# Issuing a feed-forward weight load together with its matmuls in a recurrent block

### Which function is being tuned?

```python
def _L0_attn_ref(x, ...):
    xp = x @ in_proj_w.T + in_proj_b
    x1, x2 = jnp.split(xp, 2, axis=-1)
    u = conv(x1) + conv_b            # 4 taps along the sequence, per channel
    u = silu(u)
    dA = jnp.exp(dt[:, None] * A)
    dB = dt[:, None] * B_param
    def step(h, u_t):                # 16 states per channel
        h = dA * h + dB * u_t[..., None]
        return h, jnp.einsum('bdn,dn->bd', h, C_param)
    ...
    return (ys * silu(x2)) @ out_proj_w.T + out_proj_b

def _L0_ffn_ref(x, w_gate, w_up, w_down):
    gate = jnp.einsum('bsd,hd->bsh', x, wg)
    up = jnp.einsum('bsd,hd->bsh', x, wu)
    h = jax.nn.silu(gate) * up
    return jnp.einsum('bsh,dh->bsd', h, wd)

xn = _layernorm(x)
x = x + _L0_attn_ref(xn, ...) * _silu(_L0_ffn_ref(xn, ...))
```

### What does the change do?

The load of a unit and its matmuls become one step. In a block the three units now stand ahead of scan 0, behind the two projection loads, and after scans 6 and 12; each load is issued where its matmuls are. The pending product of the two halves of a hidden slab (flush_hm, on VectorE) stays in front of the unit. In the output stage load and matmuls alternate unit by unit, where two loads were issued ahead of the loop.

```diff
-        f1_pending = []
-
-        def emit_f1_load(u):
-            if f1_idx[0] >= len(f1_units):
-                return
-            mh, hi = f1_units[f1_idx[0]]
-            f1_idx[0] += 1
-            wnm, act = (("wgr", AF.Silu) if hi == 0 else ("wur", AF.Identity))
-            h = ws_f1.emit(dr[wnm][mh], extra_load_waits=f1_load_extra[0])
-            f1_load_extra[0] = []
-            f1_pending.append((mh, hi, act, h))
-
-        def emit_f1_mms(u, cb):
-            flush_hm()
-            if not f1_pending:
-                return
-            mh, hi, act, (slot, ts, ev_t, wst) = f1_pending.pop(0)
-            if True:
+        def emit_f1(u, cb, count):
+            for _ in range(count):
+                flush_hm()
+                if f1_idx[0] >= len(f1_units):
+                    return
+                mh, hi = f1_units[f1_idx[0]]
+                f1_idx[0] += 1
                 sl = mh % 2
+                wnm, act = (("wgr", AF.Silu) if hi == 0 else ("wur", AF.Identity))
+                slot, ts, ev_t, wst = ws_f1.emit(
+                    dr[wnm][mh], extra_load_waits=f1_load_extra[0])
+                f1_load_extra[0] = []
                 lastm = None
                 for p in range(2):
                     idx, fr = rot.acquire()
...
         for i in range(NI):
-            emit_f1_load(u)
             if i + 1 < NI:
                 emit_ip_slabs(i + 1)
+            emit_f1(u, 0, 1)
             for n in range(NST):
...
-                if n in (1, 6, 12):
-                    emit_f1_mms(u, 0)
-                if n in (5, 11):
-                    emit_f1_load(u)
                 if n % 2 == 1 and n <= 11 and i + 1 < NI:
                     emit_ip_piece(i + 1, n // 2)
                 if n == 9 and i + 1 < NI:
                     emit_conv(i + 1)
+                if n in (6, 12):
+                    emit_f1(u, 0, 1)
...
-        while f1_pending:
-            emit_f1_mms(u, 0)
-        flush_hm()
+        emit_f1(u, 0, 99)
...
-                emit_f1_load(u)
-                emit_f1_load(u)
-                while f1_pending or f1_idx[0] < len(f1_units):
-                    emit_f1_mms(u, 1)
-                    emit_f1_load(u)
-                flush_hm()
+                emit_f1(u, 1, 99)
```

### What does the profiler show before the change?

One profiled execution on the slowest core, in us unless ns is written; L12 is line 12 of the kernel. 1 busy time (PEld: TensorE's weight loads), 2 busy tenths in 40 slices (PEclk: granted clock), 3 DMA queues, 4 the chain that ended last, 5 costly groups with the idle time before them and its releaser, 6 DMA issues.

```text
span 3976.8 us, 31950 instructions; the slowest of 8 cores (3961.3 to 3976.8 us)
## 1 busy us (share of the span) xinstructions
PE 2688.9 (68%) x10752; PEld 1080.0 (27%) x10752; DVE 2579.2 (65%) x1507; ACT 773.7 (19%) x1159; POOL 169.2 (4%) x324
## 2 busy tenths in 40 slices
PE   2666666666666487788726666666666664877886
PEld 1222222222222133333312222222222221333333
DVE  2899999999999801000128999999999997010001
ACT  6211111111111011231161111111111110112311
POOL 0000000000000000010000000000000000001100
PEclk9888878887888689899958888788888886998999
DMA  3111111101111253644331111111111102436433
GB/s 98 23 26 24 19 29 22 24 19 30 21 24 19 50 114 67 158 64 72 56 121 26 22 24 19 29 22 24 19 30 22 24 19 65 101 80 146 65 69 82
DMA packets 84537, 195.52 MB, mean 49 GB/s; under 512 B 10272, under 2 KB 27040, under 8 KB 84384
## 3 DMA queue, kind: packets, MB, share of 16 engines
q0 software_dynamic: 46080, 109.07, 17.2%
q1 hardware_dynamic: 38304, 84.40, 6.4%
HBM read 268.93 MB, written 33.55 MB: 76 GB/s over the span
## 4 chain that ended last, share of the span: by engine, by line
PE 35%; issue 29%; DVE 25%; DMA 6%; ACT 3%; SPq 1%; DVEq 0%; ACTq 0%; POOLq 0%
DVE bfb L580 20%; PE ps_y L600 5%; PE ps_a L796 5%; PE ps_b L796 4%; PE ps_a L437 4%; PE ps_a L486 4%; PE ps_b L437 3%; DMA bfa<-wgr 3%; PE ps_b L699 3%; PE ps_a L699 3%; DVE bfb L588 2%; PE ps_a L546 2%; PE ps_b L546 1%; DVE bfb L739 1%; ACT f32a L305 1%
## 5 line engine op out<-in xcount | busy, mean ns | idle before, releaser
L580 DVE TENSOR_TENSOR_SCAN bfb<-aa,bfb 128x2048 bf16<-128x2048 f32 x512 | 2262.3, 4418 | 79.5 <-ACT bfb L555 45.0
L600 PE MATMUL ps_y<-bfb 128*128 128x512 bf16 x2048 | 660.6, 458 | 842.2 <-DVE bfb L588 842.2
L600 PEld LDWEIGHTS ps_y<-bfb 128*128 128x128 bf16 x2048 | 194.1, 107 | 1240.5 <-issue 1128.5
L437 PE MATMUL ps_a<-xnt,bfa 128*128 128x512 bf16 x1536 | 422.0, 424 | 86.7 <-DMA bfa<-wgr 62.4
L739 DVE TENSOR_TENSOR bfb<-f32a,s_sb 128x1024 bf16<-128x1024 f32 x32 | 39.2, 1225 | 614.3 <-ACT f32a L805 614.3
L437 PE MATMUL ps_b<-xnt,bfa 128*128 128x512 bf16 x1536 | 370.1, 385 | 0.0
L486 PE MATMUL ps_a<-xnt,bfa 128*128 128x512 bf16 x1024 | 357.9, 512 | 4.2 <-ACT xnt L363 2.7
L396 DVE TENSOR_TENSOR bfa<-s_sb 128x1024 bf16<-128x1024 bf16 x96 | 66.1, 689 | 412.3 <-ACT s_sb L450 412.3
L450 ACT ACTIVATE s_sb<-ps_a,cnss 128x512 bf16<-128x512 f32 x192 | 131.9, 687 | 831.2 <-PE ps_a L437 829.8
L437 PEld LDWEIGHTS ps_a<-xnt,bfa 128*128 128x128 bf16 x1536 | 161.9, 108 | 336.5 <-issue 213.6
L486 PE MATMUL ps_b<-xnt,bfa 128*128 128x512 bf16 x1024 | 245.2, 383 | 0.0
(11 more groups left out here) (54 smaller groups left out, 1365.1 us busy)
## 6 DMA issues: line engine op xcount, KB each, us to landing
f32a<-x SPq DMA_DIRECT2D x64, 512.0 KB, 8.1
bfa<-wgr POOLq DMA_DIRECT2D x96, 256.0 KB, 3.7
bfa<-wur POOLq DMA_DIRECT2D x96, 256.0 KB, 3.7
bfb<-wdr POOLq DMA_DIRECT2D x32, 768.0 KB, 6.8
bfa<-winr POOLq DMA_DIRECT2D x64, 256.0 KB, 3.8
xg_spill<-bfb SPq DMA_DIRECT2D x32, 512.0 KB, 2.6
bfa<-woutr POOLq DMA_DIRECT2D x32, 512.0 KB, 5.2
bfb<-xg_spill SPq DMA_DIRECT2D x128, 128.0 KB, 5.1
```

What stands on the lines that cost most here:

```text
L437: (lambda wst, k, cb, p, psm: lambda e: e.matmul(psm[:, :], wst[:, 128 * k:128 * (k + 1)], xnt[:, 2048 * k + 1024 * cb + 512 * p: 2048 * k ...
L580: (lambda i, n, hs, uslot: lambda e: e.tensor_tensor_scan(hs, sb["aa"][:, 16 * i + n:16 * i + n + 1].broadcast_to([128, T]), uslot, 0.0, A ...
L600: (lambda n, pc, dg, hs: lambda e: e.matmul(ps["y"][:, 512 * pc:512 * (pc + 1)], dg, hs[:, 512 * pc:512 * (pc + 1)], start=(n == 0), stop= ...
```

### How long did it take before?

| what | value |
|---|---|
| timed runs | 3978.4 and 4132.93 us (median 4055.67) |
| profiled execution | 3978.35 us, span of the slowest core 3976.8 us |
| spans of the 8 cores | 3961.3 to 3976.8 us |
| granted TensorE clock, mean of a core | 0.846 to 0.850 |
| TensorE matmuls busy | 2688.9 us, 68% of the span |
| VectorE busy | 2579.2 us, 65% |
| of it the scans (L580), 512 of 4418 ns | 2262.3 us |
| idle of VectorE before the scans | 79.5 us |

### What was expected?

VectorE's scans were taken to set the pace in the scan stage. A third-scan wait of 5.9 us, less 0.69 us at half the blocks, gives about 5.5 us; 28 times is 155 us, from 3978 to 4130 us, range 4070 to 4175.

### Faster or slower?

Slower: a run takes 4.0% more time than it did.

The changed kernel is slower: 1.0395 times the kernel before, 95% interval 1.0371 to 1.0419. The fastest run took 4131.4 us against 3973.88 us, and the profiled execution 4148.26 us, with a span of 4146.7 us on core 0.

What follows compares the result with a forecast made beforehand.

Steps and rivals of the forecast that it cites:

- 28 block boundaries of about 5.5 us each: Scan stage: at 14 boundaries in each of two sequences the third scan waits, about 5.5 us each, 155 us.
- The mechanism: Scan stage: late unit load, released by the last projection matmul, delays the first ps_y sum; the third scan waits 5.9 us.
- The forecast's case for no change: Scan stage: load out early or its 5.8 us hidden, sum ends before the second scan; about 3980 us; within 2%: 0.08.
- The count of boundaries: Scan stage: all but the first and last block of a sequence pay, 14 boundaries in each of two sequences.
- The size of one boundary: Scan stage: third scan waits 5.9 us, half of the blocks win back 0.69 us; about 5.5 us for a block.
- 5.8 us for the load to land: Block boundary: the moved load takes the place of one issued at 591.31 us, so it lands at about 597.1 us.
- 0.69 us at half of the boundaries: Block boundary: half of the blocks win back 0.69 us, since the product of the two halves moves forward too.
- The second term: TensorE at a block boundary: from a unit's first matmul to the end of the ps_y sum behind it, 5.8 us.
- what TensorE gains later in a block: Scan stage, later in each block: TensorE's gain there is off the path, so nothing was counted for it.
- The output stage: Output stage loop: it keeps its order of instructions on each engine, so nothing was counted there.
- The granted clock alone: Rival from the experiments, scan stage: TensorE's lower granted clock is the cost; ratio 1.02 to 1.04 expected; no chance given.

### Why was the prediction right?

The forecast was 4130 us from 3978, by 28 block boundaries of about 5.5 us each; measured were 4131.4 us at best and 1.0395 (1.0371 to 1.0419) times the kernel before. The mechanism was the one forecast; that the total came so close is partly luck, as the errors below show.

- **Main cause.** The change put the first feed-forward unit of a block ahead of the block's first ps_y sum, and the unit's weight load behind a projection load that only the last projection matmul of the block before releases. TensorE runs in order, so the first sum waits for that load, and the third scan, whose buffer the first sum frees, waits for the sum: 177.5 us in 28 waits of 5.22 to 7.52 us, where the longest wait of the kernel before was 1.51 us. The span grew by 169.9 us in all.
- **Both halves are needed, and the runs show it.** With the unit in front but its load early the kernel took 3965.78 us; with the load late but the unit after scan 1 it took 3968.43 us; the kernel before took 3972.58 to 3977.78 us beside them. With the load late and the unit after scan 0 the ratio was 1.0079 (1.0050 to 1.0108): one scan of 4.42 us more in hand, and most of each wait is gone. The forecast's case for no change, a load that is out early, is what the first of these runs shows. The forecast had the unit and the sum end near 595.1 us there; by its own terms it is 596.1 (590.3 + 5.8), which is still ahead of the second scan's end at 596.98.
- **The count of boundaries was right.** The forecast left out the first block of a sequence (other work stands in front) and the last (no projection loads ahead). The trace after has exactly 14 such waits in each sequence, and none at the last block.
- **In-order TensorE, as read from the rows.** At one boundary after the change the diagonal of the first sum was written at 622.71 us, and the sum started at 632.44, behind a unit that had waited 6.66 us for its slab. The Trainium skill, "TensorE: Matmul & The Clock Gate", section "The mechanism" of its part on packing, says that matmuls start and end in program order, without reordering. The trace agrees.
- **The size of one boundary was low by 0.8 us, and one term makes it.** The forecast took 5.8 us for the load to land and 5.8 us from the unit's first matmul to the end of the sum, less 0.69 us at half of the boundaries, where VectorE's product of the two halves moves forward too: 5.5 us. The mean wait was 6.34 us (177.5 / 28). The second term was too small: from the unit's first matmul to the third scan it was 7.0 us on average over the 28 boundaries. The unit alone took 5.87 us of them, against 4.76 us (571.57 to 576.33) in the rows of the kernel before from which the forecast read its 5.8. TensorE's granted clock was 0.72 in those rows, and 0.59 while the unit ran at one boundary after the change. The landing was shorter than forecast, 5.25 us at that boundary, which gave a part of it back. The 0.69 us came as forecast: the waits were 6.02 us on average at the 14 boundaries where the product moves, 6.65 us at the others.
- **A term was left out, and it offset most of that.** The forecast put what TensorE gains later in a block off the path. The other waits of the scans for sums fell from 34.3 to 20.4 us. So 155 us (28 x 5.5 is 154; 155 comes of 5.55 before rounding) stood for 177.5 - 14 = 163.5 us on the slowest core: two errors of 22 and 14 us, in opposite directions, which is luck. On three other cores the 28 waits make 162.7 to 173.6 us, so the first error is smaller there.
- **The output stage was rightly counted as nothing.** Between the scan stages lie 724.4 us before and 723.3 us after. The loads there are queued on GpSimd in the same order and with the same waits as before; only their place in the program text relative to TensorE's matmuls changed, and that moved nothing.
- **The granted clock alone is not the cause.** It fell to 0.827 to 0.839 after the change, but the run with the unit after scan 0 had 0.853 to 0.856 and was slower than the kernel before at 0.846 to 0.850. With the unit in front and its load early it was 0.856 to 0.863: the same work in the same place, without the wait, does not lower it. TensorE's busy time went up by 115 us (2688.9 to 2803.5) with the same number of matmuls, so the slower matmuls behind a late load add to the waits; how much was not run by itself, and the last section has an estimate.

### What carries over to other kernels?

In a queue that issues loads in order, a load goes out no earlier than the last-released load ahead of it; so order loads by when they are released and needed, and put one that can go at once ahead of one that waits for work still to be done. Filler work on an in-order engine belongs behind the instruction that another engine waits for, or must have its operands landed by then. Where an engine runs two steps ahead of another, count that lead in microseconds (here two scans of 4.42 us, less the work in front): a delay within it costs nothing, and every microsecond beyond it is paid at each block.

### What did the runs show that was not expected?

- The unit's 16 matmuls took 5.75 us (626.69 to 632.44) after 6.66 us without a matmul, and about 3.6 us (584.88 to 588.5) where they followed the projection pieces without a gap. The windows of the changed kernel, with the granted clock third from the right, and below them that of the kernel with the unit in front and its load early:

```profile
620.10:626.60 6.50, 0.00 (x0) 0.00 (x0) 6.50 (x3) 0.69 (x1) 1.59 (x3) 0.84 0.76 113
626.60:632.40 5.80, 5.71 (x16) 2.13 (x17) 0.81 (x2) 0.69 (x1) 0.00 (x0) 0.59 0.05 9
```

```profile
584.80:588.50 3.70, 3.69 (x18) 1.47 (x15) 3.70 (x2) 1.37 (x2) 1.05 (x2) 1.00 0.79 168
```

  A granted 0.59 is a stretch mostly at 1.2 GHz, 1.00 one at 2.4 GHz. A wait for a load is thus paid twice, in the wait and in the slower matmuls behind it; by these rows the second part is about 2.1 us at this boundary. Over the 28 boundaries the unit took 5.87 us on average (4.72 to 6.40), so as an estimate 28 x 2.3 = 64 us of the 177.5 are matmuls at the lower clock. The Trainium skill, "TensorE: Matmul & The Clock Gate", section "What's actually happening", names these two levels and says that an idle stretch brings the lower one. These windows agree: 0.59 behind the idle stretch, 1.00 where the matmuls followed without a gap.
- Three loads of 256 KB issued within 1.1 us landed 4.5, 5.2 and 6.0 us after their issue, 0.5 us apart in issue and 1.2 to 1.3 us apart in landing. From 500 to 1000 us the loads of wgr and wur, the slabs of w_gate and w_up, took 3.8 and 3.7 us in the median in the kernel before, 5.2 and 5.1 us after the change.
